# First attention: exponentials head by head on ACT with DVE's minimum as bias, and PE's work in another order

## What was changed

The queries are stored times minus 1/4, so the scores come out negated and scaled. DVE takes the minimum per head (which is minus the maximum), straight from PSUM, and no longer subtracts. ACT reads each head's scores from PSUM and writes exp(minimum - score) to SBUF: eight instructions of 69 x 69 with the minimum as bias in place of one of 69 x 552. The score banks are free when ACT has done both units. A unit now holds other heads (two of the four banks, all their heads), and the indices of the values and outputs follow. PE's order: the second sample's scores stand behind the first turn of their own pair, in front of the projection, where they stood at the end of the pair before; the first unit of the second sample is turned, and the next tokens are, ahead of the next scores. ACT and DVE take units in a matching order.

```diff
@@ PE
-                    pe.wait_ge(s_sub, n)
+                    pe.wait_ge(s_exp, n)
@@
                 turn(i, q, 0, 0)
+                scores(i, q, 1)
                 if prev:
                     project(bi, bq, use(i, q, PROJ))
-                drained(pe, ... use(bi, bq, V))
                 turn(i, q, 0, 1)
                 if nxt:
                     values(nq, use(i, q, V))
+                drained(pe, ... use(bi, bq, V))
                 weigh(i, q, 0)
+                turn(i, q, 1, 0)
+                if two_on:
+                    turn_tokens(i + 1, q, use(i, q, HT))
                 if nxt:
+                    drained(pe, ... use(bi, bq, Q))
                     scores(ni, nq, 0)
                 if prev:
                     back(bq, use(i, q, PROJ), use(i, q, BACK))
-                turn(i, q, 1, 0)
-                if two_on:
-                    turn_tokens(i + 1, q, use(i, q, HT))
                 turn(i, q, 1, 1)
                 if two_on:
                     drained(pe, use(i, q, HT))
                     heads_of(q, Q, use(i, q, Q))
                 weigh(i, q, 1)
-                if nxt:
-                    drained(pe, ... use(bi, bq, Q))
-                    scores(ni, nq, 1)
@@ ACT
-            def exps(i, q, j):
-                for m in range(2):
-                    e = eb[2 * j + m]
-                    act.wait_ge(s_sub, unit(i, q, 2 * j + m) + 1)
-                    act.activation(e[:], e[:], ACT.Exp, scale=HD ** -0.5).then_inc(s_exp, 1)
+            def exps(i, q, j, a):
+                u = 2 * j + a
+                act.wait_ge(s_mx, unit(i, q, u) + 1)
+                for c in range(2):
+                    for h in range(4):
+                        g, o = h // 2, 2 * c + h % 2
+                        x = act.activation(eb[u][:, NT * (4 * c + h):NT * (4 * c + h) + NT],
+                                           sc[0:NT, 2 * a + g, NT * o:NT * o + NT], ACT.Exp, scale=-1.0,
+                                           bias=mx[u][:, 4 * g + o:4 * g + o + 1])
+                x.then_inc(s_exp, 1)
@@
                 turned(i, q, 0, 0)
+                exps(i, q, 1, 0)
                 turned(i, q, 0, 1)
-                exps(i, q, 1)
                 if prev:
                     with_bias(pT[bq], use(i, q, PROJ))
+                exps(i, q, 1, 1)
                 out_heads(i, q, 0)
                 turned(i, q, 1, 0)
                 if two_on:
                     to_sb(hT[q], use(i, q, HT))
+                if nxt:
+                    exps(ni, nq, 0, 0)
                 turned(i, q, 1, 1)
                 if nxt:
-                    exps(ni, nq, 0)
+                    exps(ni, nq, 0, 1)
                 out_heads(i, q, 1)
                 if two_on:
-                    to_sb(qT[q], use(i, q, Q))
+                    to_sb(qT[q], use(i, q, Q), NEG)
@@ DVE
-            def less_max(i, q, j):
...
-                    dve.tensor_reduce(x, s, X, ALU.max).then_inc(s_mx, 1)
-                    dve.wait_ge(s_mx, n + 1)
...
-                    dve.tensor_tensor(e, s, x.unsqueeze(3).broadcast_to([NT, 4, 2, NT]),
-                                      ALU.subtract).then_inc(s_sub, 1)
+            def least(i, q, j):
+                dve.wait_ge(s_S, sample(i, q, j) + 1)
+                for a in range(2):
+                    dve.tensor_reduce(mx[2 * j + a][:].rearrange("p (r h) -> p r h", r=2),
+                                      sc[0:NT, 2 * a:2 * a + 2, :].rearrange("p r (h t) -> p r h t", h=4),
+                                      X, ALU.min).then_inc(s_mx, 1)
@@
-                less_max(i, q, 1)
+                least(i, q, 1)
                 if two_on:
                     ln_stats(i + 1, q)
-                sums(i, q, 1)
+                sums(i, q, 1, 0)
                 if nxt:
                     v_pad(nq, use(i, q, V))
                 if two_on:
                     ln_apply(i + 1, q)
+                sums(i, q, 1, 1)
+                if nxt:
+                    least(ni, nq, 0)
+                if nxt:
+                    sums(ni, nq, 0, 0)
                 if prev:
                     add_proj(bi, bq, use(i, q, BACK))
                 if nxt:
-                    less_max(ni, nq, 0)
-                    sums(ni, nq, 0)
+                    sums(ni, nq, 0, 1)
```

More of the change, by code:

```diff
@@ L364, in attention @@
         s_kd = sem("s_at_kd")
-        s_S, s_mx, s_sub, s_exp, s_sum, s_rc, s_nrm = (
-            sem(f"s_at_{n}") for n in ("scores", "max", "sub", "exp", "sum", "recip", "norm"))
+        s_S, s_mx, s_exp, s_sum, s_rc, s_nrm = (
+            sem(f"s_at_{n}") for n in ("scores", "least", "exp", "sum", "recip", "norm"))
         s_T, s_te, s_PV, s_xa = (sem(f"s_at_{n}") for n in ("turned", "turned_sb", "pv", "out_sb"))
@@ L372, in attention @@
         LAST = PAIRS - 1
+        NEG = -HD ** -0.5
         HT, Q, K, V, PROJ, BACK = range(6)
@@ L486, in weigh @@
                             x = pe.matmul(vb[HP * r:HP * r + HP, m, NT * c:NT * c + NT],
-                                          k.vp[q][:, j, 8 * m + 4 * c + r, :],
+                                          k.vp[q][:, j, 8 * c + 4 * m + r, :],
                                           ets[m][:, CW * c + NT * r:CW * c + NT * r + NT], start=True, stop=True)
@@ L512, in pair @@
                 turn(i, q, 0, 0)
+                scores(i, q, 1)
                 if prev:
                     project(bi, bq, use(i, q, PROJ))
-                drained(pe, FIRST[V, 0] if isinstance(i, int) and (i, q) == (0, 0) else use(bi, bq, V))
                 turn(i, q, 0, 1)
@@ L518, in pair @@
                     values(nq, use(i, q, V))
+                drained(pe, FIRST[V, 0] if isinstance(i, int) and (i, q) == (0, 0) else use(bi, bq, V))
                 weigh(i, q, 0)
+                turn(i, q, 1, 0)
+                if two_on:
+                    turn_tokens(i + 1, q, use(i, q, HT))
                 if nxt:
+                    drained(pe, FIRST[Q, 1] if isinstance(i, int) and (i, q) == (0, 0) else use(bi, bq, Q))
                     scores(ni, nq, 0)
@@ L531, in pair @@
                 weigh(i, q, 1)
-                if nxt:
-                    drained(pe, FIRST[Q, 1] if isinstance(i, int) and (i, q) == (0, 0) else use(bi, bq, Q))
-                    scores(ni, nq, 1)
                 if two_on:
@@ L548, in _ @@
                     scores(0, 0, 0)
-            scores(0, 0, 1)
             all_pairs(pe, pair)
@@ L558, in copy, with to_sb @@
                 return act.activation(dst, src, ACT.Copy)
-            def to_sb(dst, u):
+            def to_sb(dst, u, scale=1.0):
                 b = filled(act, u)
-                copy(dst[:].rearrange("p c t -> p (c t)"), b[:, 0:2 * W2T]).then_inc(s_drained[u[0]], 1)
+                act.activation(dst[:].rearrange("p c t -> p (c t)"), b[:, 0:2 * W2T], ACT.Copy,
+                               scale=scale).then_inc(s_drained[u[0]], 1)
             def with_bias(dst, u):
@@ L581, in out_heads @@
                 act.wait_ge(s_PV, sample(i, q, j) + 1)
-                copy(oT[q][:, :, NT * j:NT * j + NT].rearrange("p (m c) t -> p m c t", m=2),
+                copy(oT[q][:, :, NT * j:NT * j + NT].rearrange("p (c m) t -> p m c t", m=2),
                      vb.rearrange("p m (c t) -> p m c t", c=2)).then_inc(s_xa, 1)
@@ L606, in _ @@
                 to_sb(hT[q], FIRST[HT, q])
-                to_sb(qT[q], FIRST[Q, q])
+                to_sb(qT[q], FIRST[Q, q], NEG)
                 to_sb(kT[q], FIRST[K, q])
-            exps(0, 0, 0)
+            for a in range(2):
+                exps(0, 0, 0, a)
             all_pairs(act, pair)
@@ L632, in ln_apply, with sums @@
                 x.then_inc(s_hn, 1)
-            def less_max(i, q, j):
[L635 to L641, removed]
-                    dve.tensor_reduce(x, s, X, ALU.max).then_inc(s_mx, 1)
-                    dve.wait_ge(s_mx, n + 1)
-                    e = eb[u][:].rearrange("p (r e t) -> p r e t", r=4, e=2)
-                    dve.tensor_tensor(e, s, x.unsqueeze(3).broadcast_to([NT, 4, 2, NT]),
-                                      ALU.subtract).then_inc(s_sub, 1)
[L648 to L656, removed]
+            def least(i, q, j):
+                dve.wait_ge(s_S, sample(i, q, j) + 1)
+                for a in range(2):
+                    dve.tensor_reduce(mx[2 * j + a][:].rearrange("p (r h) -> p r h", r=2),
+                                      sc[0:NT, 2 * a:2 * a + 2, :].rearrange("p r (h t) -> p r h t", h=4),
+                                      X, ALU.min).then_inc(s_mx, 1)
+            def sums(i, q, j, a):
+                u = 2 * j + a
+                n = unit(i, q, u)
+                dve.wait_ge(s_exp, n + 1)
+                dve.tensor_reduce(sm[u][:], eb[u][:].rearrange("p (h t) -> p h t", h=8), X,
+                                  ALU.add).then_inc(s_sum, 1)
+                dve.wait_ge(s_sum, n + 1)
+                dve.reciprocal(rc[u][:], sm[u][:]).then_inc(s_rc, 1)
```

(5 more changed lines are left out.)

## The program it belongs to

```python
qkv = jnp.einsum('bnc,cd->bnd', x, w_qkv)             # x is the layer-normalised h
qkv = qkv.reshape(B, N, 3, HEADS, HEAD_DIM).transpose(2, 0, 3, 1, 4)
q, k, v = (qkv[0], qkv[1], qkv[2])
attn = jnp.einsum('bhqd,bhkd->bhqk', q, k) * SCALE    # SCALE = HEAD_DIM ** -0.5
attn = jax.nn.softmax(attn, axis=-1)
out = jnp.einsum('bhqk,bhkd->bhqd', attn, v)
out = out.transpose(0, 2, 1, 3).reshape(B, N, C)
return jnp.einsum('bnc,cd->bnd', out, w_proj) + b_proj
```

## Where the time went without the edit

| what | value |
|---|---|
| median of 3 runs | 1215.42 us (1213.38 to 1215.72) |
| the profiled execution | 1212.33 us, its span 1210.6 us |
| PE, DVE, ACT, POOL busy over the span | 76%, 56%, 38%, 34% |
| first attention, exponentials' first and last start | 148.4 and 362.2 us |
| one pair (the first at_et copy of a pair starts at 236.45 and at 250.12 us) | 13.67 us |
| ACT's copies of turned probabilities, at_et | 64, 627 ns each |
| turned tokens on PE (four of 69x69 at 241.40 us) | 0.47 us |

### Profiler output for the unedited kernel

One profiled execution on the slowest core, in us unless ns is written; L12 is line 12 of the kernel. 1 busy time (PEld: TensorE's weight loads), 2 busy tenths in 40 slices (PEclk: granted clock), 3 DMA queues, 4 the chain that ended last, 5 costly groups with the idle time before them and its releaser, 6 DMA issues. The chain is left out here.

```text
span 1210.6 us, 21455 instructions
## 1 busy us (share of the span) xinstructions
PE 915.9 (76%) x7784; PEld 763.3 (63%) x7784; DVE 681.3 (56%) x1560; ACT 454.3 (38%) x847; POOL 415.9 (34%) x395
## 2 busy tenths in 40 slices
PE   0793388888875433999927999999999999907776
PEld 0452277677764332888716999898998999803343
DVE  3409588999874620212224566666666665537865
ACT  0223245455542251111113445445454554317621
POOL 2008444444432464700024344353444432110024
PEclk9976689999985555999965999999999999957767
DMA  9300000000004213545200000000000000000002
GB/s 186 106 1 0 1 2 2 0 0 0 0 1 148 84 38 104 188 153 176 89 19 10 1 11 4 7 10 0 8 0 8 5 1 1 1 0 1 1 24 51
DMA packets 33076, 43.54 MB, mean 36 GB/s; under 512 B 8944, under 2 KB 27394, under 8 KB 33028
## 3 DMA queue, kind: packets, MB, share of 16 engines
q1 hardware_dynamic: 23536, 33.67, 9.4%
q0 software_dynamic: 8256, 8.34, 2.7%
q10 hardware_dynamic: 1236, 0.91, 0.3%
HBM read 34.21 MB, written 9.04 MB: 36 GB/s over the span
## 5 line engine op out<-in xcount | busy, mean ns | idle before, releaser
L1556 DVE TENSOR_TENSOR ta_o_lo<-ps,ta_o_hi 128x552 fp32r<-128x552 f32 x128 | 93.7, 732 | 138.6 <-ACT ta_o_hi L1418 138.6
L1418 ACT ACTIVATE ta_o_hi<-ps 128x552 fp32r<-128x552 f32 x128 | 81.4, 636 | 211.3 <-PE ps L1347 211.3
L1364 PE MATMUL ps<-ta_o_hi,tied_w_hi 128*128 128x276 f32 x512 | 155.1, 303 | 0.4 <-DVE ta_o_lo L1556 0.4
L1366 PE MATMUL ps<-ta_o_hi,tied_w_lo 128*128 128x276 f32 x512 | 148.4, 290 | 0.0
L1365 PE MATMUL ps<-ta_o_lo,tied_w_hi 128*128 128x276 f32 x512 | 148.4, 290 | 0.0
L1682 POOL TENSOR_TENSOR ta_e<-ta_e,ta_rc 69x552 f32<-69x552 f32 x64 | 71.0, 1109 | 157.0 <-DVE ta_rc L1544 156.8
L706 POOL TENSOR_TENSOR at_e<-at_e,at_rc 69x552 f32<-69x552 f32 x64 | 69.5, 1106 | 96.3 <-DVE at_rc L656 96.3
L1364 PEld LDWEIGHTS ps<-ta_o_hi,tied_w_hi 128*128 128x128 f32 x512 | 96.8, 189 | 6.6 <-issue 6.1
L1365 PEld LDWEIGHTS ps<-ta_o_lo,tied_w_hi 128*128 128x128 f32 x512 | 97.1, 190 | 0.0
L1366 PEld LDWEIGHTS ps<-ta_o_hi,tied_w_lo 128*128 128x128 f32 x512 | 96.8, 189 | 0.0
L1345 PE MATMUL ps<-ta_at_hi,ta_xhi 69*128 69x276 f32 x256 | 78.3, 306 | 6.7 <-DVE ta_at_lo L1549 3.8
(11 more groups left out here) (248 smaller groups left out, 2178.5 us busy)
## 6 DMA issues: line engine op xcount, KB each, us to landing
w<-in_L_ffn_W SPq DMA_DIRECT2D x16, 1024.0 KB, 8.0
ex_tied_w<-in_L_attn_weight POOLq DMA_DIRECT2D x4, 1024.0 KB, 9.3
img_hi<-in_x SPq DMA_DIRECT2D x4, 576.0 KB, 11.7
expert_rows<-zero SPq DMA_DIRECT2D x4, 552.0 KB
ex_x<-expert_rows SPq DMA_DIRECT2D x8, 276.0 KB
expert_outputs<-ex_y SPq DMA_DIRECT2D x8, 276.0 KB
img_lo<-in_x SPq DMA_DIRECT2D x2, 576.0 KB, 18.4
out<-H SPq DMA_DIRECT2D x8, 144.0 KB
```

Of the source, the lines that this page charges most:

```text
L1364: pe.matmul(o, w_hi, o_hi, start=(g == 0 and t == 0), stop=False)
L1366: x = pe.matmul(o, w_lo, o_hi, start=False, stop=(g == 3 and t == 7))
L1418: return act.activation(dst, src, ACT.Copy)
L1556: dve.tensor_tensor(r(ol), vb[:, :, 0:CW].rearrange("p j (h t) -> p j h t", h=4), r(oh), ALU.subtract).then_inc(s_ol, 1)
```

## A guess before measuring

The prediction took a ring of waits through ACT's exponentials and output copy to bind: its terms sum to 14.0 us a pair against 13.67, so 16 x 0.35 = 5.6 us more, giving 1221 us, between 1198 and 1246 us.

## On the chip

New time over old: 1.076, so slower.

The changed kernel takes 1309.55 us (median of 4 runs, 1299.57 to 1312.74) against 1215.57 us for the kernel before in the same runs: a ratio of 1.076, 95% interval 1.0709 to 1.0812, or 94 us more. The profiled execution took 1299.57 us (its span 1297.8 us); it is the fastest, the others took 1308 to 1313 us.

The account below looks back on a forecast made before the run.

Parts of the forecast that it names:

- one ring of waits: Closed chain through score banks, ACT's exponentials and output copy, first turn: 14.0 us a pair against 13.67, 5.6 us more.
- DVE's saving of the subtractions: On DVE, four subtractions of 0.729 us fewer per pair, 2.9 us, said to be off the path once the ring binds.
- PE's work as fixed at 12.0 us a pair: On PE, work said to stay as before, 26.40 / 30 x 13.67 = 12.0 us per pair, a floor.
- slower exponentials alone: On ACT, small exponentials at 0.25 us each would make the ring 15.4 us and the time 1243 us.
- DVE's remaining work: DVE's busy time per pair without the four subtractions, said to fall to about 9.6 us.
- The cost of the small exponentials: On ACT, 32 small exponentials for four large: 0.20 to 0.21 us each, 1.75 us per unit of eight.
- The rival: Experiments' second theory: on ACT, eight small exponentials (1.76 us) for one large (0.66 us) lengthen the ring; no chance given.

Follow-up runs that it names:

- run 15: Not a label: "In one run 15 matmuls" means the changed kernel with 15 unread matmuls ahead of each pair's query matmuls; 1252.41 us, ratio 1.0303.

## Review

### Why the prediction was wrong

**The main cause.** In the changed kernel DVE adds the finished projection to the residual (`add_proj` in the diff) only behind the sums of the next pair's first unit. Those sums wait for eight exponentials. The addition is what frees the PSUM bank that the next query matmuls need, so PE idles up to 3.3 us in each of 13 pairs, 42.9 us in total, and behind the idle time it runs at a lower granted clock (0.79 from 170 to 440 us, against 1.00 in the kernel before from 170 to 340 us). With that one addition put back ahead of the sums, and nothing else changed, the kernel took 1220.8 us in place of 1309.55 us. That is 89 us less; taken each against the kernel before in its own round (1212.93 and 1215.57 us), 86 of the 94 us are gone.

**How it splits.** In one run 15 matmuls whose result nobody reads stood ahead of the query matmuls of each pair and filled the gap. The wait stayed as long as it was (4.13 us from the turn to the queries, against 4.00), the granted clock was 1.00, and the kernel took 1252.41 us. So about 57 us are the lower clock's (1309.55 - 1252.41) and about 32 us the bare wait's (1252.41 - 1220.8); the rounds differ by some 2 us. The waits agree: 3.3 us, less the 1.03 us that stay with the addition put back, are 30 us in 13 pairs. In the traces the same eight records of query matmuls take 1.11 to 1.18 us behind a full queue or a short wait, and 2.18 us behind 3.29 us of idle time, at a granted clock of 0.50 (255.41 to 261.00 us), the level of 1.2 GHz. The Trainium skill's page "TensorE: Matmul & The Clock Gate", section "What's actually happening", says that the throttled state is the default and that activity lifts it, to 2.4 from 1.2 GHz. This trace agrees.

**The step that failed.** The prediction added up one ring of waits, 14.0 us a pair: the score banks held for ACT's exponentials, and the first turn of a pair held for the output copy. It called DVE's saving of the subtractions off the path once that ring binds, and never walked DVE's new order against the two banks that serve in turn, so the wait of the queries for the addition was a term put at nothing. The addition, which frees such a bank, had moved behind the next pair's minima, which wait for scores, and behind the sums, which wait for exponentials; on PE the queries had moved closer to the turning back that fills the bank. What the runs showed in its place is that wait, 3.3 us in a pair, of which the place behind the sums makes 2.3, and the clock behind it. The prediction also took PE's work as fixed at 12.0 us a pair, which held only at the full clock: in the profiled execution ten of the 13 pairs took 20.5 us. Neither was among the ways to a much slower kernel that it priced; that way was slower exponentials alone, 1243 us. A slip without effect: DVE's remaining work was put at 9.6 us a pair, while 26.73 / 30 x 13.67 - 2.9 gives 9.3, and 9.2 were measured with the addition put back.

**What held.** The cost of the small exponentials was estimated at 0.20 to 0.21 us each and 1.75 us per unit of eight, from two biased instructions of 138 columns; measured were 1.75 to 1.79 us. The ring was computed as 14.0 us a pair; with the addition put back a pair took 13.79 us, and the kernel took 1220.8 us, 0.68% more than before (0.45 to 0.91%), where 1221 had been forecast for the change. That closeness is partly luck: of the 8 us the 13 steady pairs gave only 1.8 (0.14 each), while 4.8 us came ahead of and behind them, where the pipeline fills and empties, which the sum left out. So the sum fits a kernel that the change did not make.

**The rival.** ACT's additional work is a real but small cost. With one large exponential for a unit (all heads with the first head's minimum) and the late addition, the kernel still took 1254.57 us and PE still waited 2.0 us a pair; with the early addition as well, 1206.87 us. The late addition thus costs about 48 us even with cheap exponentials and 89 us with the small ones, which lengthen the very wait that it stands behind; the small exponentials cost 14 to 16 us where the addition is early and 52 to 55 us where it is late.

**Was PE's new order at fault?** Not by itself. The small exponentials in the order of the kernel before took 1315.59 us: there both scores of a pair stood behind 16 exponentials in a row (3.38 us). The new order breaks that wait: with the addition ahead of the sums and all else as in the change it came out 8 us over the kernel before.

Not tried: the addition ahead of the minima too, and the late addition in the kernel before. Whether the 0.7 to 1.0 us that the queries still wait can be had back is open.

### What to carry to other kernels

When queues are reordered, go through every buffer that is used in turn and ask of each release where its instruction now stands in its own engine's queue, and what the instruction ahead of it waits for. A short drain, off the path by its busy time, can cost the wait that it is put behind: here 0.68 us of addition cost 86 to 89 us. And when PE is going to idle for some microseconds in each turn of a loop, count the matmuls behind the gap at both clocks: here the slow clock cost about 57 us and the gap itself about 32.

### What was not expected of the hardware

- In the changed kernel the same gap of 3.3 us had two prices. In the first three pairs the matmuls were slow from the queries (217.44 us, 2.05 us long) until the keys (220.49, 1.44 us), and full speed was back with the turn at 221.77: 17.4 us a pair. Later they stayed slow from the queries at 234.91 us through the projection at 242.30 (3.40 us against 2.15), and full speed was back with the turn at 245.54: 20.5 us a pair. Three pairs at the low price save 3 x 3.1 = 9 us, and the profiled execution took 1299.57 us where the others took 1308 to 1313; that the others had fewer such pairs is likely, but not shown. With one large exponential for a unit the gap was 2.0 us, and there too pairs of 16.0 to 16.2 us stood beside pairs of 19.0 us, every third one. With the addition put back, gaps of 1.03 us and 0.82 us in each pair left the clock at 1.00.
- An exponential of 69 columns from PSUM with a pointer bias lasts 303 to 388 ns, but eight in a row take 1.75 us, so one starts about 0.21 us after the other ((1.75 - 0.31) / 7). The Trainium skill's page "ScalarE: Activation LUTs", section "Rules for kernel authors", budgets about 0.3 us for each with such a bias and 0.83 ns for each element; that is an estimate of 0.36 us for 69, which agrees with the length of one (mean 336 ns), while a row of them goes faster.
- Fifteen matmuls a pair whose result nobody reads made the changed kernel 57 us faster, though they sat in front of the work on the path. With 20 they outlasted the gap, and the kernel took 1267.97 us in place of 1252.41 us.
